# Attention and normalisation of a fused transformer block in quarters of two row tiles, with the first half's routing among the last up products

### What is the reference?

```python
x = x + tanh(g_ffn[0])   * ffn(layernorm(x))            # gate, up, down: 256 -> 704 -> 256
x = x + tanh(g_xattn[1]) * attn(ctx, layernorm(x))      # the mix with a top-k similarity mask
x = x + tanh(g_ffn[1])   * moe(layernorm(x))            # 8 experts, each row goes to 2 of them

def ffn(x):  return ((silu(x @ gate.T * gs) * (x @ up.T * us)) @ down.T) * ds
def attn(ctx, adj):                                      # per batch, 256 x 256
    sim = (Q @ K.T) / ...
    A = sigmoid(sim) * (sim >= kth_largest(sim, 76))
    A = (A + A.T) / 2
    return (1 - gamma) * adj + gamma * A
def moe(x):
    scores = x @ router.T
    mult, sel = masked_top2(scores)
    y = (silu(x @ w1[e].T) * (x @ w3[e].T)) @ w2[e].T    # for every expert e
    return sum over the two selected e of mult * y
```

### What was edited?

PARTS becomes four parts of two tiles, and the statistics keep one column per tile of all eight. On TensorE the first half's down products signal after each pair of tiles, the turning of both parts stands ahead of the last up product, and the router behind it. VectorE adds each pair of down products when it is signalled. The second half's first attention step and its turning stand elsewhere among the first expert blocks. The list of shares (`("list", 1)`) moves from behind the first expert's down product to behind the router of the third part, and to another place in PSUM, for which the first expert's down product waits for the third part's rows (`x3_ready`). The weights e1 and e3 of experts 5 and 6 are loaded as soon as the up products are through, and e2 after the last down product. The search's fill steps are spread anew.

```diff
@@ -362,11 +362,11 @@
 
 
         WARM_UP = 14
-        PARTS = ((0, HT), (HT, HT // 2), (HT + HT // 2, HT // 2))
-        TURN_BANK = (6, 5, 7)
+        PARTS = tuple((t, 2) for t in range(0, T, 2))
+        TURN_BANK = (6, 7, 5, 7)
         KEPT_BANK = 6
         COUNT_BANK = (0, 5)
-        LIST_BANK = (2, 7, 7, 5)
+        LIST_AT = ((2, 0), (6, C), (7, 0), (5, 0))
         Y_BANK = 6
 
...
@@ -374,15 +374,15 @@
...
-                    ("ffn_up", 0, 4), ("ffn_up", 0, 5), ("turn_ffn", 2), ("turn_ffn", 3), ("ffn_up", 1, 0), ("ffn_down", 0),
-                    ("lost", 0), ("ffn_up", 1, 1),
-                    ("kept", 0), ("ffn_up", 1, 2), ("ffn_up", 1, 3), ("ffn_up", 1, 4),
-                    ("ffn_up", 1, 5), ("turn_moe", 0), ("router", 0), ("ffn_down", 1, 0), ("count", 0), ("ffn_down", 1, 1), ("list", 0),
-                    ("lost", 1), ("ffn_down", 2, 0), ("ffn_down", 2, 1),
-                    ("turn_x", 0), ("kept", 1), ("up1", 0), ("turn_x", 1), ("up3", 0),
-                    ("up1", 1), ("turn_x", 2), ("up3", 1), ("down", 0), ("list", 1),
-                    ("up1", 2), ("turn_moe", 1), ("turn_x", 3), ("up3", 2), ("router", 1), ("turn_moe", 2), ("down", 1),
-                    ("up1", 3), ("router", 2), ("turn_x", 4), ("up3", 3), ("count", 1), ("down", 2),
+                    ("ffn_up", 0, 4), ("ffn_up", 0, 5), ("turn_ffn", 2), ("turn_ffn", 3), ("ffn_up", 1, 0),
+                    ("ffn_down", 0, 0), ("ffn_down", 0, 1), ("ffn_down", 1, 0), ("lost", 0), ("ffn_down", 1, 1), ("ffn_up", 1, 1),
+                    ("kept", 0), ("ffn_up", 1, 2), ("ffn_up", 1, 3), ("ffn_up", 1, 4), ("turn_moe", 0), ("turn_moe", 1), ("ffn_up", 1, 5),
+                    ("router", 0), ("router", 1), ("ffn_down", 2, 0), ("count", 0), ("ffn_down", 2, 1), ("list", 0),
+                    ("ffn_down", 3, 0), ("ffn_down", 3, 1), ("lost", 1),
+                    ("turn_x", 0), ("up1", 0), ("turn_x", 1), ("up3", 0),
+                    ("up1", 1), ("kept", 1), ("turn_x", 2), ("up3", 1), ("down", 0),
+                    ("up1", 2), ("turn_moe", 2), ("turn_x", 3), ("turn_moe", 3), ("up3", 2), ("router", 2), ("list", 1), ("router", 3), ("up1", 3), ("down", 1),
+                    ("turn_x", 4), ("up3", 3), ("count", 1), ("down", 2),
...
@@ -392,12 +392,12 @@
...
-                     ("ffn_up", 1, 0), ("ffn_up", 1, 1),
-                     ("attn_scale", 0), ("ffn_up", 1, 2), ("ffn_up", 1, 3), ("norm_moe", 0), ("ffn_up", 1, 4), ("ffn_up", 1, 5),
-                     ("turn_moe", 0), ("odds", 0),
-                     ("copy_x", 0), ("attn_scale", 1), ("silu", 0), ("copy_x", 1), ("attn_scale", 2), ("norm_moe", 1), ("silu", 1), ("copy_x", 2), ("norm_moe", 2), ("scale_y", 0),
-                     ("turn_moe", 1), ("silu", 2), ("turn_moe", 2), ("copy_x", 3), ("scale_y", 1),
-                     ("silu", 3), ("copy_x", 4), ("scale_y", 2), ("silu", 4), ("odds", 1), ("copy_x", 5), ("scale_y", 3),
+                     ("ffn_up", 1, 0), ("attn_scale", 0), ("ffn_up", 1, 1), ("attn_scale", 1), ("ffn_up", 1, 2),
+                     ("norm_moe", 0), ("norm_moe", 1), ("ffn_up", 1, 3), ("ffn_up", 1, 4),
+                     ("turn_moe", 0), ("turn_moe", 1), ("ffn_up", 1, 5), ("odds", 0),
+                     ("copy_x", 0), ("attn_scale", 2), ("silu", 0), ("copy_x", 1), ("attn_scale", 3), ("silu", 1), ("copy_x", 2),
+                     ("norm_moe", 2), ("norm_moe", 3), ("turn_moe", 2), ("silu", 2), ("copy_x", 3), ("turn_moe", 3), ("scale_y", 0),
+                     ("silu", 3), ("scale_y", 1), ("copy_x", 4), ("scale_y", 2), ("silu", 4), ("odds", 1), ("copy_x", 5), ("scale_y", 3),
...
@@ -407,21 +407,23 @@
...
-                     ("ffn_up", 0, 4), ("move", 2, 1), ("ffn_up", 0, 5), ("ffn_up", 1, 0), ("keep", 0),
-                     ("ffn_up", 1, 1), ("ffn_down", 0), ("attn_stats", 0), ("attn", 0), ("attn_scale", 0),
-                     ("ffn_up", 1, 2), ("attn_out", 0), ("moe_stats", 0), ("ffn_up", 1, 3), ("norm_moe", 0), ("ffn_up", 1, 4),
-                     ("ffn_up", 1, 5), ("choices", 0), ("onehots", 0), ("tokens", 0), ("ranks", 0), ("ffn_down", 1), ("ids", 0),
-                     ("odds", 0), ("attn_stats", 1), ("keep", 1), ("attn_scale", 1),
-                     ("ffn_down", 2), ("attn_stats", 2), ("attn", 1), ("attn_out", 1), ("attn_scale", 2), ("moe_stats", 1),
-                     ("attn_out", 2), ("gate", 0), ("moe_stats", 2), ("norm_moe", 1), ("shares", 0), ("norm_moe", 2), ("gate", 1),
-                     ("coefs", 0), ("spare", 0), ("choices", 1), ("gate", 2), ("choices", 2),
+                     ("ffn_up", 0, 4), ("move", 2, 1), ("ffn_up", 0, 5),
+                     ("ffn_down", 0), ("attn_stats", 0), ("keep", 0), ("ffn_up", 1, 0), ("ffn_down", 1), ("attn_stats", 1),
+                     ("attn_scale", 0), ("attn", 0), ("ffn_up", 1, 1), ("attn_scale", 1), ("attn_out", 0), ("moe_stats", 0),
+                     ("attn_out", 1), ("moe_stats", 1), ("ffn_up", 1, 2), ("norm_moe", 0), ("norm_moe", 1), ("ffn_up", 1, 3),
+                     ("ffn_up", 1, 4), ("ffn_up", 1, 5), ("choices", 0), ("choices", 1), ("onehots", 0), ("tokens", 0), ("ranks", 0),
+                     ("ids", 0), ("odds", 0), ("ffn_down", 2),
+                     ("attn_stats", 2), ("ffn_down", 3), ("attn_stats", 3), ("attn_scale", 2), ("keep", 1),
+                     ("attn_scale", 3), ("gate", 0), ("attn", 1), ("attn_out", 2), ("moe_stats", 2),
+                     ("attn_out", 3), ("moe_stats", 3), ("norm_moe", 2), ("spare", 0), ("norm_moe", 3), ("shares", 0), ("gate", 1),
+                     ("choices", 2), ("coefs", 0), ("choices", 3), ("gate", 2),
...
         POOL_ORDER = [("gather_rows", 0), ("gather_rows", 1), ("norm_var", 0), ("spread", 0), ("spread", 1), ("gather_rows", 2),
...
-                      ("attn_stats", 0), ("moe_stats", 0),
-                      ("gather", 0), ("gather", 1), ("attn_stats", 1), ("gather", 2), ("attn_stats", 2), ("moe_stats", 1),
-                      ("moe_stats", 2), ("gather", 3), ("gather", 4), ("gather", 5), ("gather", 6), ("gather", 7),
+                      ("attn_stats", 0), ("attn_stats", 1), ("moe_stats", 0), ("moe_stats", 1),
+                      ("gather", 0), ("gather", 1), ("gather", 2), ("gather", 3), ("attn_stats", 2), ("attn_stats", 3),
+                      ("gather", 4), ("gather", 5), ("gather", 6), ("gather", 7), ("moe_stats", 2), ("moe_stats", 3),
...
@@ -471,7 +473,10 @@
...
             def load_expert(e):
-                for w, src in ((e1, e1_in), (e3, e3_in), (e2, e2_in)):
+                load_weights(e, ((e1, e1_in), (e3, e3_in), (e2, e2_in)))
+
+            def load_weights(e, pieces):
+                for w, src in pieces:
                     sp.dma_start(w[:, e * 1024:(e + 1) * 1024], src[e]).then_inc(experts_loaded[e], 16)
 
...
             for p, (t, n) in enumerate(PARTS):
-                if p == 1:
-
+                if p == 2:
+
+                    sp.wait_ge(ffn_u_done, 2 * FULL)
+                    sp.wait_ge(ffn_g_done, 2 * IT)
+                    for e in (5, 6):
+                        load_weights(e, ((e1, e1_in), (e3, e3_in)))
                     sp.wait_ge(down_done, len(PARTS))
-                    load_expert(5)
-                    load_expert(6)
+                    for e in (5, 6):
+                        load_weights(e, ((e2, e2_in),))
 
                 sp.wait_ge(x3_ready, p + 1)
...
             def norm_moe(p):
                 t, n = PARTS[p]
-                if p == 0:
+                if t < HT:
                     act.wait_ge(xnT_done, XT["turn_ffn", 3] + 1)
                 else:
 
-                    act.wait_ge(rows_stored[0], 16)
-                    act.wait_ge(xnT_done, XT["turn_moe", 0] + 1)
+                    act.wait_ge(rows_stored[p - 2], 16)
+                    act.wait_ge(xnT_done, XT["turn_moe", p - 2] + 1)
                 act.wait_ge(norm_scales, p + 1)
                 for i in range(t, t + n):
                     ins = act.activation(xn[:, i % HT, :], xr[:, i, :], ACT.Identity, bias=ns[:, i:i + 1],
-                                         scale=rstd[:, i % HT:i % HT + 1])
+                                         scale=rstd[:, i:i + 1])
...
-            FILL = {("move", 2, 1): 1, ("ffn_up", 0, 5): 14, ("attn_scale", 0): 2, ("norm_moe", 0): 2, ("ffn_up", 1, 5): 2, ("tokens", 0): 2, ("ids", 0): 3}
+            FILL = {("move", 2, 1): 1, ("ffn_up", 0, 5): 10, ("attn_scale", 0): 1, ("norm_moe", 1): 1, ("ffn_up", 1, 3): 1, ("ffn_up", 1, 4): 2, ("tokens", 0): 2, ("ranks", 0): 1, ("odds", 0): 4}
...
@@ -1326,7 +1336,7 @@
                 if it < FULL:
                     dve.wait_ge(ffn_u_done, h * FULL + it + 1)
                 if h == 1:
-                    dve.wait_ge(down_done, 1)
+                    dve.wait_ge(down_done, 2)
                 at, bank = (0, 2 + n % 2) if it < FULL else (P - TAIL, n % 2)
```

(77 more changed lines are left out.)

### What did one profiled run look like?

One profiled execution on the slowest core, in us unless ns is written; L12 is line 12 of the kernel. 1 busy time (PEld: TensorE's weight loads), 2 busy tenths in 40 slices (PEclk: granted clock), 3 DMA queues, 4 the chain that ended last, 5 costly groups with the idle time before them and its releaser, 6 DMA issues.

```text
span 247.7 us, 3835 instructions
## 1 busy us (share of the span) xinstructions
PE 226.3 (91%) x1286; PEld 177.0 (71%) x1287; DVE 122.6 (50%) x428; ACT 87.8 (35%) x188; POOL 79.7 (32%) x103
## 2 busy tenths in 40 slices
PE   8998989998999888999889999999999999999930
PEld 8687664444874337889788998999999996666520
DVE  0577798589979777469942594921111111111100
ACT  0883276787001544023423162222223222223310
POOL 6004213520000110034481222756643222444450
PEclk9999999999999996799979999999999999999995
DMA  5776239549910022007971111233321132121000
GB/s 136 214 276 205 65 97 347 197 166 420 410 66 1 0 85 85 3 23 259 342 214 23 24 23 20 57 64 62 67 27 21 21 36 26 21 25 13 3 5 4
DMA packets 16450, 25.69 MB, mean 104 GB/s; under 512 B 4331, under 2 KB 12015, under 8 KB 16432
## 3 DMA queue, kind: packets, MB, share of 16 engines
q1 hardware_dynamic: 10304, 19.81, 22.5%
q0 software_dynamic: 4320, 5.25, 12.0%
q10 hardware_dynamic: 1808, 0.40, 0.9%
HBM read 20.99 MB, written 5.77 MB: 108 GB/s over the span
## 4 chain that ended last, share of the span: by engine, by line
PE 73%; DVE 7%; issue 6%; ACT 6%; another core or an unknown queue 2%; POOL 2%; DMA 1%; DVEq 0%; POOLq 0%; ACTq 0%
PE PS L1900 17%; PE PS L1781 11%; PE PS L1922 9%; PE PS L1796 7%; PE PS L1928 7%; PE PS L1611 4%; PE PS L1942 3%; PE PS L1665 3%; PE PS L1841 2%; DVE stat L956 2%; PE PS L1663 2%; PE PS L1632 1%; PE PS L1653 1%; PE PS L1886 1%
## 5 line engine op out<-in xcount | busy, mean ns | idle before, releaser
L1900 PE MATMUL PS<-hT,e 128*128 128x128 f32 x480 | 59.7, 279 | 0.4 <-ACT hT L869 0.4
L1900 PEld LDWEIGHTS PS<-hT,e 128*128 128x128 f32 x480 | 57.9, 195 | 1.3 <-ACT hT L869 0.8
L1577 DVE TENSOR_TENSOR hT<-th,PS 128x512 f32<-128x512 f32 x20 | 13.7, 686 | 60.7 <-PE PS L1900 35.5
L1781 PE MATMUL PS<-xnT,e 128*128 128x512 f32 x88 | 39.8, 600 | 3.2 <-ACT xnT L814 1.9
L1781 PEld LDWEIGHTS PS<-xnT,e 128*128 128x128 f32 x88 | 16.0, 190 | 22.7 <-issue 19.1
L1922 PE MATMUL PS<-e,hT 128*128 128x256 f32 x120 | 28.5, 381 | 0.0
L1796 PE MATMUL PS<-e,hT 128*128 128x256 f32 x96 | 23.9, 410 | 0.0
L1922 PEld LDWEIGHTS PS<-e,hT 128*128 128x128 f32 x120 | 21.7, 190 | 2.8 <-issue 0.5
L568 POOL TENSOR_TENSOR rstd<-veps,nhalf 128x4 f32<-128x4 f32 (+1 forms) x8 | 7.7, 962 | 47.0 <-DVE veps L965 47.0
L1796 PEld LDWEIGHTS PS<-e,hT 128*128 128x128 f32 x96 | 19.7, 208 | 3.4 <-issue 0.5
L879 ACT ACTIVATE th<-PS 128x512 f32<-128x512 f32 x20 | 11.9, 596 | 24.2 <-PE PS L1900 15.5
(11 more groups left out here) (271 smaller groups left out, 329.8 us busy)
## 6 DMA issues: line engine op xcount, KB each, us to landing
e<-e_in SPq DMA_DIRECT2D x24, 512.0 KB, 6.5
x<-x_in SPq DMA_DIRECT2D x2, 512.0 KB, 7.3
graph_rows<-e SPq DMA_DIRECT2D x4, 256.0 KB, 2.2
e<-gw_in SPq DMA_DIRECT2D x1, 768.0 KB
e<-uw_in SPq DMA_DIRECT2D x1, 640.0 KB
e<-dw_in SPq DMA_DIRECT2D x1, 640.0 KB
out_dram<-x SPq DMA_DIRECT2D x1, 512.0 KB, 2.9
xn_rows<-xn SPq DMA_DIRECT2D x1, 512.0 KB, 2.9
```

Of the source, the lines that this page charges most:

```text
L1577: dve.tensor_tensor(hh[me], th[:, me, :], PS[:, 2 + me, :], ALU.mult).then_inc(gated, 1)
L1781: mm = pe.matmul(PS[:, bank, :], w[:, k, it * P:(it + 1) * P], xnT[:, h, k, :], start=(k == 0), stop=(k == 1))
L1900: mm = pe.matmul(PS[:, bank + q, f * P:(f + 1) * P], w[:, k * F + f * P:k * F + (f + 1) * P], xgT[q][:, k, :], start=(k == 0), stop=(k == 1))
```

### How long did it take before?

| what | before |
|---|---|
| measured time, median of 3 | 251.64 us |
| profiled execution: its time, span | 249.68 us, 247.7 us |
| busy share PE / DVE / ACT / POOL | 91% / 50% / 35% / 32% |
| mean granted TensorE clock | 0.968 |
| granted clock, 96 to 100 us | 0.50 |
| granted clock, 125 to 130 us | 0.66 |
| fourth down product of the first half begins on PE | 69.62 us |
| VectorE begins to add the down products (L1340) | 76.83 us |
| VectorE busy, 82 to 92 us | 7.75 of 10 us |
| first transposition of gathered rows (L1886) | 112.29 us |
| last down product of the expert blocks ends | 234.38 us |

### What was expected?

TensorE, 91% busy, was taken to bound the kernel. From 251.6 us, 5.5 us came off before the expert blocks and 1.2 us within them, giving near 245 us, with a range of 241.5 to 249 us.

### What happened to the run time?

Change in run time: -3.3%.

The changed kernel takes 241.2 us, the median of ten runs between 240.59 and 243.29 us; the kernel before took 250.68 us in the ten runs it is compared with (247.69 to 254.69). The ratio is 0.9666, with a 95% interval from 0.9618 to 0.9714. The profiled execution took 241.11 us with a span of 239.1 us, where it was 249.68 and 247.7 us before.

The account below looks back on a forecast made before the run.

Parts of the forecast that it names:

- The direction and the mechanism: Whole kernel: faster by over 1% (chance 0.83), by removing TensorE's idle time before the expert blocks and the low clock following.
- 5.5 us for the stretch up to the gathered rows: Between up products and expert blocks: about 6 us gained from waits and low clock, less some 0.5 us for smaller operations.
- 1.2 us for the first expert blocks: Expert blocks: moving the share list saves 3.2 us of wait and slow up products, about 2 us given back.
- a loss of 2.3 us for the down product: First expert blocks: one tile's down product takes about 5.1 us at clock 0.50, 2.8 us two steps later.
- an estimate of 0.8 us for the router: Router's products ahead of the slow down product: perhaps 0.8 us lost to the low clock, an estimate.
- three waits whole: TensorE before the expert blocks: 1.05 us for a hidden tile, 0.78 for normalised rows, 1.23 for their copy, 3.06 in all.
- the fixed cost of smaller VectorE operations: First half's chain in quarters: some 0.5 us taken off the gain of about 6 us.
- The start near 67.5 us: First half's chain on VectorE: in quarters it can begin near 67.5 us, behind the second down product, instead of 76.83.
- 2 us for new waits: Expert blocks: about 2 us given back, as the first down product awaits the third part's rows and turning follows VectorE closely.
- The way to the other side: Up products and first expert blocks: VectorE falls behind, TensorE waits, the clock falls there too; time ends at 252 us.
- The expert loads: Loads of expert weights: they should stay off the path; no size given.

### Why was the prediction right, and what it sized too small?

**The direction and the mechanism held.** The forecast was 245 us, from 251.64 us before, with a range from 241.5 to 249 us. The kernel takes 241.2 us, 0.3 us under the lower end; by the ratio of 0.9666 to runs of the kernel before in the same sets it is 243.2 us on the forecast's scale (251.64 times 0.9666). Both terms of the sum were too small: 5.5 us for the stretch up to the gathered rows, which measured 7.0 us, and 1.2 us for the first expert blocks, which measured 1.96 us.

**The main cause is the early start of the first half's chain.** The chain is the addition of the down products, the attention step and the two normalisations, on VectorE and ScalarE. The kernel before added the down products of the first half at 76.83 us, and TensorE, at the end of the up products, waited 0.24 us for a hidden tile, 0.78 us for the normalised rows and 1.23 us for their copy. In quarters VectorE begins at 69.11 us and the three waits are gone. With the chain alone put back, so that it starts at 76.48 us with everything else as changed, TensorE's time from the second half's first transposition to the gathered rows grows from 49.08 to 54.37 us, that is 5.29 of the 7.00 us that the change saves there (56.08 before), and the kernel takes 248.01 us. With the turning of the rows alone put back behind the last up product, the same stretch grows by 0.91 us in the execution with a trace; the median of four runs was 244.81 us, 3.6 us above the changed kernel's, and no trace shows where the rest of that lies. What is left of the 7.00 us, 0.8 us, was not taken apart.

Whether the quarters are needed for the early start was not tried. In the kernel before, the last of the four down products was done on TensorE at 72.4 us, and VectorE then took up the hidden tiles and the top-k mask up to 76.83 us. With the halves kept and only VectorE's order changed, the chain could have begun up to 4.4 us earlier, by the difference of these two times; what that alone is worth is open.

**About half of that gain is the clock and not the wait.** Behind those waits the granted clock stood at 0.50, which is 1.2 GHz, from 96 to 101 us, and the first down product took 5.12 us instead of 2.84. With products of no use in the last two of the waits the kernel before kept its clock, and the same stretch took 52.74 us, 3.34 us less, though the rows came no earlier. The forecast had a loss of 2.3 us for the down product and an estimate of 0.8 us for the router, 3.1 us; the router's loss measured 1.15 us (3.00 against 1.85). The Trainium skill reports, on the page "TensorE: Matmul & The Clock Gate", section "A second HAM failure mode: psum-queue depth-cycling", a kernel in which short idle times between groups of products came often enough for the clock to go to and fro between its two levels. The trace here has one fall and one return of that kind, behind four waits of 1.05, 0.24, 0.78 and 1.23 us in some 10 us; with the last two filled the fall stayed out, though the first two remained.

**The term of 5.5 us for the stretch up to the gathered rows was put together wrongly in part.** It took off three waits whole, 1.05, 0.78 and 1.23 us, or 3.06 us, added the 3.1 us of slow products, and gave back some 0.5 us for the fixed cost of smaller VectorE operations. The first of these waits, for a hidden tile, did not go: it is 0.98 us. In its place went two that the sum left out, 0.36 us ahead of the transposition of the attention mask and 0.24 us ahead of the last up product. Together TensorE's idle time there fell from 4.76 to 2.08 us, by 2.68 us, less than the forecast's 3.06. Its busy time fell by 4.32 us, of which 3.41 us are the slow down product (5.12 to 2.86) and the router; the other 0.9 us were not traced to single products. The cost of 0.5 us that was given back shows nowhere on the path: the one wait in the chain's stretch that ends on VectorE is the 0.98 us, no longer than before. The start near 67.5 us that was forecast for the chain came at 69.11 us, since VectorE was still at the threshold search. So the wait that stayed and the two that were left out partly made up for each other, which is luck, and the larger sum comes from the busy time and from the cost that was not met.

**The term of 1.2 us for the expert blocks measured 1.96 us** (from the first gathered rows to the late list, 40.83 us before and 38.87 after). The forecast took 3.2 us for the wait and slow products at the share list and gave back 2 us for new waits. The new waits are there, 0.47, 0.19, 0.62 and 0.37 us, or 1.65 us; but the clock stays at 1.00 behind them, and a wait of 0.54 us ahead of a router went as well. With the list put back behind the first expert's down product, and VectorE's shares one step earlier as before, TensorE waits 4.56 us for the shares, and this stretch is 5.02 us longer: in this order the move is needed for any gain there.

**The way to the other side did not come.** VectorE was to fall behind with the quarters, so that TensorE would wait for hidden tiles at a low clock, 252 us in all. TensorE waits 0.98 us for one, where it was 1.05 us before, and the clock does not fall behind that. A loss of that kind does come with a late chain: with its late start put back, still in quarters, TensorE waited 2.27 us for a hidden tile, the clock fell to 0.50, and the up products behind it took 5.40 us instead of 3.70. There it was ScalarE, busy with the chain, that came late to the tile.

**The expert loads lie off the path, as forecast.** With both loads whole again behind the last down product, TensorE's stretches up to the gathered rows and from there to the late list take 49.09 and 38.88 us, against 49.08 and 38.87.

### What carries over to other kernels?

A chain of small steps that ends just as TensorE runs out of products can cost twice, as here: once as a wait and once as slow products behind it. Price both from rows, the second by the same instruction at full clock elsewhere in the trace, and ask of each wait whether the change removes what it waits for. Starting the chain early was worth 5.29 us of TensorE's time here; the one change of TensorE's own order that was tried alone was worth 0.91 us where the clock held. And when such a chain is cut finer, look at what VectorE reaches later for it: here the shares, whose list had to move too.

### What did the runs show of the hardware?

The clock did not answer to a wait in the same way each time. A wait of 0.72 to 0.73 us ahead of the same instructions near 24 us was followed by a clock of 1.00 in six profiled executions, those of the kernel before and of the changed kernel among them, and by slow products, 1.6 to 1.7 us longer in all, in two others (a mean clock of 0.76 from 24 to 31 us in each). The Trainium skill, on the page "TensorE: Matmul & The Clock Gate", section "What's actually happening", says of the rise of the clock in a kernel's first products that the monitor of activity runs freely and does not start with the kernel, so that the moment of the rise varies. The same would fit the two outcomes of one wait, but no run here shows the cause.

One such early fall is larger than the 0.9 us that the place of the turning made in the traces. Kernels that differ by 1 us are therefore compared here by stretches of the trace between the same instructions, and a median of four runs does not decide between them.

A product that nobody reads is a cheap probe: with 16 of them in three waits the kernel before was 4.68 us shorter between the second half's first transposition and the late list, though no useful work was moved.
